# Attention with woven-in projections: the maxima's turn and the projections at other steps

## The edit

The step in which the maxima are turned and sent on goes from the third of a half step (`kt` 2) to the fifth (`kt` 4). The projections go from steps 5, 8, 11, ..., 26 of a batch to steps 5, 9, 13, ..., 33. Counted within their half steps, they stood at `kt` 5, 0, 3, 6, 1, 4, 7 and 2, and stand at `kt` 5 and 1 in turns. Everything else follows from these two constants.

```diff
-    TURN_KT = 2
-    PROJECT = {5 + 3 * n: (n // QT, n % QT) for n in range(KT)}
+    TURN_KT = 4
+    PROJECT = {5 + 4 * n: (n // QT, n % QT) for n in range(KT)}
```

## The program it belongs to

```python
xn = _layernorm(x, axis=-1)
q = (xn @ Wq).reshape(B, T, 16, 16); k, v = ...        # 4 groups, repeated over 4 heads each
weights = softmax(einsum('bqhd,bkhd->bhqk', q, k) * 16 ** -0.5)
s = einsum('bhqk,bkhd->bqhd', weights, v).reshape(B, T, 256) @ Wo
h = silu(xn @ wg.T) * (xn @ wu.T)                      # 768 hidden units, dequantised weights
g = silu(h @ wd.T)
return x + s * g
```

## Where the time went without the edit

| what | value |
|---|---|
| median of 3 runs | 3310.27 us (3307.39 to 3311.2) |
| the profiled execution's own time | 3308.9 us |
| its span in the profile | 3307.1 us |
| TensorE matmul, busy | 3187.4 us (96%) |
| VectorE, busy | 2777.6 us (84%) |
| ScalarE, busy | 2591.3 us (78%) |
| GpSimd, busy | 697.7 us (21%) |
| VectorE's maxima: count, busy, idle just before them | 2048, 2351.6 us, 143.7 us |
| ScalarE's exponentials: count, busy, idle just before them | 4096, 2194.0 us, 193.4 us |
| mean granted TensorE clock | 0.990 of full speed |

### Its profile

One profiled execution on the slowest core, in us unless ns is written; L12 is line 12 of the kernel. 1 busy time (PEld: TensorE's weight loads), 2 busy tenths in 40 slices (PEclk: granted clock), 3 DMA queues, 4 the chain that ended last, 5 costly groups with the idle time before them and its releaser, 6 DMA issues.

```text
span 3307.1 us, 74850 instructions
## 1 busy us (share of the span) xinstructions
PE 3187.4 (96%) x29379; PEld 1101.2 (33%) x29379; DVE 2777.6 (84%) x2999; ACT 2591.3 (78%) x5025; POOL 697.7 (21%) x903
## 2 busy tenths in 40 slices
PE   7999999997999999999999999999999999999997
PEld 3555555551222222222222222222222222222222
DVE  5555555559999999999999999999999999999992
ACT  2443444335989898989899999999998989898986
POOL 3544454440020202020101111110102020202012
PEclk9999999997999999999999999999999999999999
DMA  3223222331232222323242322222233222232311
GB/s 95 86 82 89 76 82 86 88 93 30 72 73 82 67 85 60 95 54 96 53 106 58 99 78 68 78 70 79 70 87 67 86 62 85 60 95 53 103 56 65
DMA packets 323493, 253.64 MB, mean 77 GB/s; under 512 B 126848, under 2 KB 283776, under 8 KB 323200
## 3 DMA queue, kind: packets, MB, share of 16 engines
q1 hardware_dynamic: 323200, 249.56, 27.7%
HBM read 155.06 MB, written 93.32 MB: 75 GB/s over the span
## 4 chain that ended last, share of the span: by engine, by line
PE 59%; ACT 15%; issue 2%; DMA 0%; POOL 0%; ACTq 0%; DVE 0%; POOLq 0%; SPq 0%
PE psum L911 29%; PE psum L898 16%; ACT probs L1005 13%; PE psum L123 10%; PE psum L930 4%; ACT o_sum L980 2%; PE psum L921 1%; DMA inv_wide<-inverses 0%; ACTq L1004 0%; DMA inverses<-inv_b 0%; POOL y_b L1070 0%; DMA wo<-w_o 0%; DVE minus_max L152 0%; POOL o_norm_t L1063 0%; POOL y_b L1072 0%
## 5 line engine op out<-in xcount | busy, mean ns | idle before, releaser
L152 DVE TENSOR_REDUCE minus_max<-psum 128x1 f32<-128x1024 f32 x2048 | 2351.6, 1216 | 143.7 <-PE psum L123 116.1
L1005 ACT ACTIVATE probs<-psum 128x512 f32<-128x512 f32 x4096 | 2194.0, 597 | 193.4 <-PE psum L898 121.9
L911 PE MATMUL psum<-probs,v_ones 128*32 128x256 f32 x16384 | 1309.2, 391 | 50.3 <-ACT o_sum L980 50.3
L898 PE MATMUL psum<-q_stack,k_stack 50*128 50x512 f16 x4096 | 1249.7, 383 | 4.9 <-DMA wo<-w_o 4.8
L123 PE MATMUL psum<-k_stack,q_stack 48*128 48x512 f16 x4096 | 1224.4, 385 | 15.7 <-DVE minus_max L152 14.5
L911 PEld LDWEIGHTS psum<-probs,v_ones 128*32 128x32 f32 x16384 | 326.5, 108 | 849.1 <-issue 428.2
L898 PEld LDWEIGHTS psum<-q_stack,k_stack 50*128 50x128 f16 x4096 | 251.8, 93 | 866.9 <-ACT probs L1005 739.4
L1054 POOL CAST max_parts<-max_turned 16x128 f16<-16x128 f32 x127 | 35.5, 280 | 1645.1 <-ACT max_turned L989 1645.1
L442 DVE SCALAR_TENSOR_TENSOR h_t<-psum,silu_gate 128x512 f32<-128x512 f32 x192 | 132.8, 692 | 224.0 <-ACT silu_gate L673 224.0
L564 PE MATMUL psum<-xn_high,w_half 128*128 128x512 f16 x768 | 292.3, 381 | 8.8 <-issue 8.8
L564 PE MATMUL psum<-xn_low,w_half 128*128 128x512 f16 x768 | 292.1, 380 | 0.0
(11 more groups left out here) (76 smaller groups left out, 1469.7 us busy)
## 6 DMA issues: line engine op xcount, KB each, us to landing
q_stack<-q_parts SPq DMA_DIRECT2D x768, 64.0 KB, 2.6
outputs<-o_sum SPq DMA_DIRECT2D x128, 256.0 KB, 2.0
x_t<-x SPq DMA_DIRECT2D x32, 512.0 KB, 4.4
q_parts<-parts SPq DMA_DIRECT2D x64, 256.0 KB, 2.1
gate_rows<-gate_t SPq DMA_DIRECT2D x32, 512.0 KB, 3.2
x_b<-x SPq DMA_DIRECT2D x16, 1024.0 KB, 7.7
gate_b<-gate_rows SPq DMA_DIRECT2D x16, 1024.0 KB, 10.4
o_b<-outputs SPq DMA_DIRECT2D x64, 256.0 KB
```

Source lines behind the costliest of these rows:

```text
L152: self.nc.vector.tensor_reduce(self.minus_max[:, half, unit:unit + 1], self.psum[:, bank:bank + 2].rearrange("p a n -> p (a n)"), AX.X, AL ...
L898: pe.matmul(psum[:, use % S_BANKS], maxima.k_stack[rows, g, kt * P:(kt + 1) * P], maxima.q_stack[rows, g, half, HEAD_AT[j]], start=True, s ...
L911: ins = pe.matmul(psum[32 * j:32 * j + 32, O_BANK, queries], maxima.v_ones[:, g, kt], probs[:, kt % NR, HEAD_AT[j], queries], start=(kt == ...
L1005: nc.scalar.activation(probs[:, kt % NR, j], psum[:, use % S_BANKS], ACT.Exp, scale=SCORE_SCALE).then_inc(s_read, 1)
```

## Timing with the edit

Change in run time: +0.17%.

The changed kernel takes 3314.9 us (median of 19 runs, 3310.14 to 3320.24), the kernel before 3309.43 us in runs beside it (19 runs, 3307.32 to 3311.76). The ratio is 1.0017 with a 95% interval of 1.001 to 1.0024: about 5.5 us slower, where about 17 us less was forecast. The profiled execution of the changed kernel took 3320.24 us, the longest of the 19; its span is 3318.4 us, and its mean granted TensorE clock is 0.987 (0.990 before).

What follows compares the result with a forecast made beforehand. VectorE was taken to bound half steps without projections, TensorE and ScalarE those with them. Savings of 0.9 to 1.35 us per batch over fifteen batches, 14 to 20 us, middle 17, gave 3293 us, range 3283 to 3306.

Steps and rivals of the forecast that it cites:

- a half step without projections would neither gain nor lose by a later turn: Half steps without projections: VectorE sets the pace, 18.46 us for 16 row maxima; turning in the fifth step wins nothing.
- a projection beside the copy of outputs, and none beside the turn: Projections' new places: four lone and four beside the copy per batch save 0.9 to 1.35 us, over fifteen batches 14 to 20.
- a lone one: Projection alone in its step: costs ScalarE waits of 0.20 and 0.58 us and a copy of 0.37, about 1.15 us.
- one projection beside the turn: Projection in the third step: waits 0.60 instead of 0.20 us, leaves another 0.36; about 1.6 us, removal saves 0.45.
- the place beside the copy: Projection in the second step, beside the copy of outputs: costs about 0.9 us, saving 0.15 to 0.3 us each.
- about 9 us would remain for a split and four small transfers: Maxima turned two steps (about 4.6 us) later: about four steps, some 9 us, remain for sending, so lateness is unlikely.
- late rows: Rows of maxima reaching the stacked queries 0.3 us after TensorE wants them; held unlikely, slower overall 0.08.
- The price of the rival: Strongest way to slower: rows 0.3 us late in 127 half steps lose 38 us, about 3331 us; slower overall 0.08.

## Afterwards

### Why the prediction was wrong

The main cause of the outcome is that TensorE waited once per batch for the rows of maxima, which had been sent behind 3 MB of other transfers: in the profiled execution this made 14 half steps longer by 23.7 us together. Moving the turn alone from the third to the fifth step made the kernel 21.2 us slower; moving both constants but issuing the three large transfers behind the maxima instead of ahead of them made it 13.2 us faster. The projections' places alone, with the turn left where it was, gave 11.5 us.

**That a half step without projections would neither gain nor lose by a later turn** was right for VectorE's pace (18.46 us for 16 maxima before and after), and wrong at the one half step of each batch whose maxima came late.

**That a projection beside the copy of outputs, and none beside the turn, would save 14 to 20 us** was right in its mechanism and a little too large: 13.2 us came, once the waits were away. The four half steps of a batch that hold the projections shrank by 0.84 us together, just below the 0.9 to 1.35 us forecast, and their lengths show the term that was too large. Without projections a half step takes 18.46 us, with two projections alone in their steps it took 20.59 us, so a lone one cost 1.07 us. With one projection beside the turn it took 19.83 us: 1.37 us, 0.3 us more than a lone one, where 0.45 us were forecast. (The prediction put this place at 1.6 us, though the waits that it names for it, 0.40 and 0.36 us on top of a lone one's 1.15 us, add up to 1.91 us.) With a lone one and one beside the copy a half step takes 20.43 us, so the place beside the copy saves 0.16 us, the low end of the 0.15 to 0.3 us forecast. ScalarE's rows alone promise more: beside the copy it waits 0.80 us, copies 0.27 us longer and runs the next twelve exponentials in 6.50 instead of 6.79 us, 0.78 us in all, where a projection alone takes 1.14 us. Why the half steps give back less than these rows stays open.

**That about 9 us would remain for a split and four small transfers, so that late rows were unlikely,** is the step that failed. It went wrong three times. The time was shorter: TensorE runs ahead of ScalarE, and in one batch it wanted the rows 6.7 us after ScalarE had begun to read the turn (1512.81 to 1519.48). Most of that was spent before the data could move: the read, GpSimd's two instructions (0.28 and 0.42 us) and the four issues took until 1516.91, so 2.6 us were left. And the four transfers were not alone: the store of the previous result and the loads of input and gate, 1 MB each, had been issued 6 us earlier and held the DMA engines at a share of 0.95 to 1.09 until about 1519.4. The rows came at 1521.78, 2.3 us too late. The prediction had looked at the transfers of the maxima alone, not at what the sync engine issues ahead of them.

Before the change the same 3 MB stood ahead of the same rows, and in one batch of that kernel they filled the DMA engines to 1671.0; but there the last issue ended at 1667.99 and TensorE began at 1674.79, so 3.8 us were left when they were done, where in the changed kernel's batch it was 0.1 us (1519.4 to 1519.48). The later turn used up the slack from both ends. In the program the large transfers stand behind the maxima of the half step before, so they moved with the turn: the store was issued 1.4 to 3.0 us ahead of ScalarE's copy of outputs in that half step before the change, and is issued 1.3 to 2.7 us behind it now (14 batches each). No run held the large transfers at their old moment with the turn late. In the trace the slack shows in no wait: a transfer that arrives in time is not listed by any view that ranks waits. The Trainium skill's page "DMA: Bandwidth & Descriptors", section "Queues, rings and completion order", says that on each DMA engine the descriptors of one issuing engine's row are consumed in ring order; the trace agrees, with 4.9 us from the last issue to the arrival behind the large transfers and at most 2.8 us without them, and with 10.2 us from issue to landing for the copy of outputs that was issued between the two, where the median of such copies is 2.3 us.

**The price of the rival** was also off. It was put at 0.3 us in all of 127 half steps, 38 us. It came in 14 half steps, one per batch, with 0.16 to 5.2 us each, 23.7 us in the profiled execution. In the medians it is 17 to 21 us: 17.0 us from the gain of the projections alone (11.5 us) to the loss of both (5.5 us), 18.7 us from the gain with the large transfers issued later (13.2 us), and 21.2 us where the turn was moved alone. So the two changes do not simply add up: apart they would make 9.7 us of loss. The changed kernel's times spread over 10 us, those of the kernel before over 4.4 us; waits that vary from run to run would do that, but no run isolated it.

Part of the price is not the wait itself. In three of the 14 batches TensorE's gap was 2.3 to 2.7 us, and the mean granted clock of four microseconds behind it was 0.50 to 0.57; in the other eleven the gap was at most 1.4 us, and the clock stayed at 1.00. Those three half steps lost 5.2, 5.0 and 4.3 us, 14.5 of the 23.7 us, the other eleven 0.16 to 1.45 us.

Not tried: sending the maxima from another engine's queue.

### What to carry to other kernels

Before a small transfer that gates the next stage is sent later, count its slack from the end of its issue to the first instruction that needs it, and list everything that the same queue issues ahead of it in every phase of the loop, the rare large transfers too; a slack that no wait shows is still being used. Often the remedy is the order of issue, not the moment: with the large transfers behind the small ones, the kernel with the late turn took 3297.5 us, the one with the early turn and the old order 3299.2 us, no difference clear of noise. A constant that moves one issue also moves what is issued behind it on the same queue. And a change of two constants is two changes: here, tried apart, one gave 11.5 us and the other took 21.2 us.

### What the runs showed of the hardware that was not expected

At a TensorE wait of 2.3 us the clock halved. By stretch, in the changed kernel: before the wait, behind it, and later (granted clock, DMA share, GB/s are the last three columns):

```profile
1510.00:1518.00 8.00, 8.00 (x93) 2.08 (x85) 7.99 (x8) 7.59 (x16) 0.70 (x2) 1.00 1.05 336
...
1523.00:1527.00 4.00, 4.00 (x28) 0.67 (x24) 2.56 (x3) 2.22 (x6) 0.00 (x0) 0.50 0.01 4
1530.00:1540.00 10.00, 9.94 (x109) 2.66 (x109) 9.65 (x9) 9.45 (x19) 0.70 (x2) 1.00 0.07 27
```

The same eight matmuls of the values took 0.64 us ahead of the wait and 1.08 us behind it (timeline of TensorE):

```profile
1518.84 0.64 PE L911 MATMUL psum<-probs,v_ones 128*32 128x256 f32 x8
1521.78 0.61 PE L898 MATMUL psum<-q_stack,k_stack 50*128 50x512 f16 x1 [2.30 <-DMA q_stack<-max_parts]
...
1522.74 1.08 PE L911 MATMUL psum<-probs,v_ones 128*32 128x256 f32 x8
```

A granted clock of 0.50 is the lower of TensorE's two levels, 1.2 GHz, and 1.00 the upper, 2.4 GHz. Here the clock fell in the last 0.4 us of the wait of 2.3 us and stayed at the lower level until about 1528.2, more than 6 us behind it, and the half step lost 5.2 us, more than twice the wait. Behind a gap of 0.77 us in the next batch the clock stayed at 1.00. With the turn moved alone, the clock went to 0.50 at gaps of 2.21 and 2.34 us, and those half steps lost 5.0 and 3.9 us; at a gap of 2.11 us in another batch it stayed at 1.00, and that half step lost 2.2 us.
